# Decoder layer on one core: the load of the cross-attention context moves from GpSimd's queue to SyncE's and to an earlier place in the order

## What was changed

In the order, the stage `cross_load` leaves the middle of the iteration p = 5 (it was mingled into `sweep1(6)`) and stands at the iteration's head, behind `stacks` for pair 7 and ahead of all of `sweep2(5)` and `sweep1(6)`. The two transfers of the context, 1536 KB and 65 KB, are issued by SyncE instead of GpSimd, ahead of the weights that SyncE loads in the same stage. GpSimd has no part in the stage any more.

```diff
             if 0 < p < NP - 2:
                 put("stacks", p + 2)
+            if p == NP - NSTACK:
+                put("cross_load")
             if p == 0:
...
                 context = []
-                if p == NP - NSTACK:
-                    context = [(0, lambda: put("cross_load"))]
                 if p == NP - 2:
...
-            elif kind == "cross_load":
-                for p in range(NP - NSTACK, NP):
-                    pool.wait_ge(*stacks_landed(p))
-                engine.dma_start(context[:, 0:NFULL, :],
-                                 A["ctx"][0, 0:NFULL * P, :].rearrange("(t p) d -> p t d", p=P)).then_inc(ctx_in, 16)
-                engine.dma_start(context[0:S - NFULL * P, NFULL, :], A["ctx"][0, NFULL * P:S, :]).then_inc(ctx_in, 16)
...
                 for p in range(NP - NSTACK, NP):
                     sp.wait_ge(*stacks_landed(p))
+                engine.dma_start(context[:, 0:NFULL, :],
+                                 A["ctx"][0, 0:NFULL * P, :].rearrange("(t p) d -> p t d", p=P)).then_inc(ctx_in, 16)
+                engine.dma_start(context[0:S - NFULL * P, NFULL, :], A["ctx"][0, NFULL * P:S, :]).then_inc(ctx_in, 16)
                 load_pair(0), load_pair(1), load_out(0), load_out(1)
```

## The program it belongs to

```python
x = x + _L0_attn_ref(_layernorm(x), Wq, Wk, Wv, Wo)              # causal, 16 heads of 16, ALiBi; x is 2048 x 256
x = x + _L0_xattn_ref(_layernorm(x), ctx_1024, ctx_1024, ...)    # 16 heads of 64; ctx_1024 is 1601 x 256
x = x + _L0_ffn_ref(_layernorm(x), kernel, ...)                  # one fp8-quantised 256 x 256 product
```

## Baseline

| | |
|---|---|
| time, median of 3 runs (lowest to highest) | 1909.29 us (1903.01 to 1917.22) |
| time of the profiled execution | 1917.22 us |
| span of the profiled execution | 1915.4 us |
| busy: PE, DVE, POOL, ACT | 92%, 66%, 49%, 48% of the span |
| chain that ended last, by engine | PE 77%, DVE 16%, ACT 4%, issue 3%, DMA 0% |
| queue q0 (software, from GpSimd) | 448 packets, 1.64 MB |
| queue q1 (hardware) | 27354 packets, 30.95 MB |

### Its profile

The page is one execution under the profiler, slowest core; times in us unless marked ns, Lnnn a source line. Parts: engine busy times, 40 slices in busy tenths (PEclk is TensorE's granted clock), DMA queues, the critical chain, the costliest instruction groups (busy, mean ns, idle before and its releaser), DMA issues.

```text
span 1915.4 us, 29763 instructions
## 1 busy us (share of the span) xinstructions
PE 1765.8 (92%) x10698; PEld 887.4 (46%) x10698; DVE 1271.4 (66%) x2503; ACT 920.5 (48%) x1866; POOL 942.4 (49%) x802
## 2 busy tenths in 40 slices
PE   7989898999888999999999999999999999999983
PEld 3544444444445544445445545545545544554431
DVE  5677787777723657766656656756665665677888
ACT  2346667667765243344454454444445445444441
POOL 1000000000002366668888888888898888881111
PEclk9879999899988899999999999999999999999995
DMA  4232311341011000000000000000000000000001
GB/s 115 34 37 35 36 15 22 36 72 28 1 56 33 11 0 1 1 11 4 1 11 4 1 10 4 1 11 4 1 11 1 4 1 1 4 11 23 1 28 39
DMA packets 27948, 34.50 MB, mean 18 GB/s; under 512 B 4299, under 2 KB 25560, under 8 KB 26341
## 3 DMA queue, kind: packets, MB, share of 16 engines
q1 hardware_dynamic: 27354, 30.95, 9.0%
q0 software_dynamic: 448, 1.64, 0.2%
HBM read 14.99 MB, written 4.19 MB: 10 GB/s over the span
## 4 chain that ended last, share of the span: by engine, by line
PE 77%; DVE 16%; ACT 4%; issue 3%; POOL 0%; DMA 0%; ACTq 0%; DVEq 0%; POOLq 0%
PE psum L974 17%; PE psum L954 14%; PE psum L939 9%; DVE maxima L1247 9%; PE psum L860 8%; PE psum L772 6%; PE psum L810 4%; PE psum L835 4%; PE psum L1005 3%; PE psum L927 3%; PE psum L872 2%; PE psum L986 2%; DVE parts_room L1341 1%; DVE stack_room L1297 1%; PE psum L887 1%
## 5 line engine op out<-in xcount | busy, mean ns | idle before, releaser
L1247 DVE TENSOR_REDUCE maxima<-psum 128x1 f32<-128x400 f32 (+5 forms) x1664 | 859.1, 579 | 312.1 <-PE psum L939 213.3
L747 POOL TENSOR_TENSOR parts_room<-parts_room,weights_room 128x512 f32<-128x512 f32 (+1 forms) x565 | 705.7, 1282 | 138.2 <-ACT weights_room L1137 138.2
L1137 ACT ACTIVATE weights_room<-psum 128x512 f32<-128x512 f32 (+1 forms) x757 | 405.3, 599 | 491.0 <-PE psum L954 428.2
L1065 ACT ACTIVATE weights_room<-psum 128x512 f32<-128x512 f32 (+3 forms) x640 | 300.2, 534 | 175.4 <-PE psum L835 96.7
L954 PE MATMUL psum<-stack_room,dk_hi 64*128 64x512 f32 (+1 forms) x1408 | 266.2, 411 | 8.5 <-ACT weights_room L1137 5.1
L939 PE MATMUL psum<-k_later,stack_room 64*128 64x400 f32 (+1 forms) x896 | 243.2, 412 | 22.5 <-DVE stack_room L1297 14.6
L939 PEld LDWEIGHTS psum<-k_later,stack_room 64*128 64x128 f32 x896 | 128.7, 184 | 221.4 <-issue 121.9
L974 PE MATMUL psum<-weights_room,parts_room 128*64 128x512 f32 (+1 forms) x754 | 204.6, 610 | 0.0
L974 PE MATMUL psum<-weights_room,late_room 128*64 128x512 f32 (+1 forms) x760 | 202.2, 604 | 0.0
L1461 POOL DMA_DIRECT2D parts_room<-ctx_dram x1 | 1.3, 1281 | 394.6 <-DMA stack_room<-alibi 394.6
L835 PE MATMUL psum<-stack_room,stack_room 51*128 51x512 f32 (+3 forms) x640 | 139.7, 436 | 36.9 <-DVE maxima L1247 34.6
(11 more groups left out here) (138 smaller groups left out, 1928.8 us busy)
## 6 DMA issues: line engine op xcount, KB each, us to landing
stack_room<-parts_room SPq DMA_DIRECT2D x84, 128.0 KB
x_block<-x_dram SPq DMA_DIRECT2D x8, 512.0 KB, 4.8
x_middle<-x_block SPq DMA_DIRECT2D x4, 512.0 KB, 3.1
x_block<-x_middle SPq DMA_DIRECT2D x4, 512.0 KB, 3.9
out_dram<-x_block SPq DMA_DIRECT2D x8, 256.0 KB, 2.1
stack_room<-parts_room SPq DMA_DIRECT2D x24, 64.0 KB
parts_room<-ctx_dram POOLq DMA_DIRECT2D x1, 1536.0 KB, 7.8
stack_room<-shift_rows SPq DMA_DIRECT2D x64, 2.0 KB
```

What stands on the lines that cost most here:

```text
L747: engine.tensor_tensor(sum_[:kw, :], old[:kw, :], weights[u % NP_WEIGHTS][:kw, :], ALU.add) \
L1065: engine.activation(w_self[s % NW][:, m, 0:n], bank_of(use + m)[:, 0:n], ACT.Exp, scale=SELF_SCALE).then_inc(emptied(use + m), 1)
L1137: engine.activation(weights[u % NP_WEIGHTS][:kw, :], pair_scores[u % NSCORES][:kw, :], ACT.Exp, scale=CROSS_SCALE).then_inc(pair_exp, 1)
L1247: engine.tensor_reduce(maxima[:, p % 2, i // TB, n, i % TB, ch:ch + 1], bank_of(use + n)[:, 0:real - k0], AX.X, ALU.max) \
```

## On the chip

Run time went up by 0.58%.

| | before | after |
|---|---|---|
| median | 1912.68 us (17 runs, 1903.01 to 1923.18) | 1922.55 us (17 runs, 1911.17 to 1936.14) |
| ratio | | 1.0058, 95% interval 1.0036 to 1.0080 |
| span of the profiled execution | 1915.4 us | 1916.1 us |

The kernel became slower by 0.58%, which is 11.1 us of 1912.7 us, with an interval of 6.9 to 15.3 us. Another 21 executions of the changed kernel, which are not in the ratio, took 1914.21 to 1941.97 us, with a median of 1926.86 us. The two profiled executions are only 0.7 us apart, so the whole span of one trace says nothing here. An execution's time goes with TensorE's clock: of the runs after, the one of 1911.17 us had a mean granted clock of 0.963, the one of 1936.14 us had 0.945. The cause has to be read at the place where the change acts.

A forecast was written before the change was run, and what follows sets the result against it. The prediction took PE and DVE to bound the kernel in turn from about 405 to 445 us. ACT's stop of about 7.5 us less 3 us of slack loses some 4 us: 1909.3 + 4 = 1913 us, range 1901 to 1926 us.

The forecast's parts named there:

- The load can't start earlier, and GpSimd gains nothing: Context load: starts when the last stacks land, 422.9 us; freeing GpSimd of 1.3 us and weights about 7 us sooner worth nothing.
- SyncE blocks, issues the context in 1 to 2 us, the weights in some 7.6 us, and the "rows" transfers land about 435 us: SyncE's stream: waits from 419.4 to 422.9 us, then issues context and weights; first "rows" transfers go out about 432 us.
- ACT stops for 7.5 us at the cast that writes the buffer again: ACT at the cast of 427.45 us: stops about 7.5 us for late "rows" transfers, with the exponentials behind it.
- PE has 3 us of slack, so some 4 us are lost: PE during ACT's stop: banks and waiting weights carry it 3 us, leaving a loss of some 4 us.
- Later "rows" stages find their transfers landed: "Rows" stages after the first delayed one: their transfers have already landed.
- The way that the prediction named to the other side: Little issue time, stacks landed before SyncE is ready, ACT's stop hidden in idle time, earlier weights helping: about 1906 us.

## Afterwards

### Why the prediction was right in its direction and too low in its size

The main cause of the 11.1 us: a cast on ACT stops PE, because transfers that it has to wait for are sent late. The load of the context and the weights now stood ahead of the small "rows" transfers, which carry the row maxima out of one of two `shift_rows` buffers. SyncE waited 3 us for the last stacks and then issued 16 transfers, so the first small one left 12.2 us after SyncE had finished with the stacks, instead of 0.05 us. ACT may not write its buffer again before those transfers have landed: of the four casts around this place, the third waited for what reads the buffer of the first. While it is stuck, PE, which needs the PSUM bank that the cast must empty, stands too. With the place of the load moved alone and the context left to GpSimd, the kernel took 1928.91 us, ratio 1.0076 (1.0046 to 1.0107); with the context given to SyncE alone, at its old place, 1.0022 (0.9991 to 1.0053); with the whole change and a third buffer, so that the cast need not wait, 1.0008 (0.9976 to 1.0039).

- **The load can't start earlier, and GpSimd gains nothing:** right. The landing of the stacks releases it in both, and with the context given to SyncE alone the stretch from the second of the four casts to the fourth took 28.89 us against 28.91 us before. The weights left 5.7 us earlier on the clock of the trace before (429.36 − 5.70 us, against 429.37 us); the prediction said about 7 us, though its own terms make it about 5. Nothing hung on it.
- **SyncE blocks, issues the context in 1 to 2 us, the weights in some 7.6 us, and the "rows" transfers land about 435 us:** right. The context took 1.2 us of issuing and the rest 7.9 us. In the trace after the transfers landed at 440.3 us, in a stage that ran 5.7 us later than before (its first cast at 414.21 us, not 408.51 us), which is 434.6 us on the clock of the trace before.
- **ACT stops for 7.5 us at the cast that writes the buffer again:** right in kind and about in size. The trace after shows only 3.11 us, since in that execution the clock was at 0.50 from about 422 to 432 us, before the cast, and ACT was late itself. Without that fall the cast was due at 433.15 us (414.21 us plus the 18.94 us that lay between these casts before), 7.1 us ahead of the landing. With the place moved alone and the clock full up to the stop, the wait was 8.82 us.
- **PE has 3 us of slack, so some 4 us are lost:** this is the term that was mis-sized. PE waited 2.74 us of ACT's 3.11 us in the change, 8.46 us of 8.82 us with the place moved alone, and 11.2 us of 11.56 us when SyncE also waited for the context: a slack of 0.4 us. Banks and waiting weights were taken as 3 us of room. But the bank that the stuck cast must empty is itself in the ring of seven, and PE comes round to it fast: with the third buffer, where nothing is stuck, the transpose into that bank started at 436.45 us and the next use of the bank at 437.82 us, 1.4 us later.
- **Left out of the sum:** the clock. PE stood still, the clock fell from 2.4 to 1.2 GHz and was still low when PE started again: PE's first two steps behind the stop, the fold and the product with the values, took 1.92 and 1.86 us, against 1.01 and 0.99 us with the third buffer. What the four casts lost beyond ACT's wait was 1.7 us in both traces: 37.65 us from the second to the fourth in the change, less the 32.84 us with the third buffer and the 3.11 us of wait; and 39.42 us with the place moved alone, less the 28.91 us of before and the 8.82 us of wait. The Trainium skill, page "TensorE: Matmul & The Clock Gate", section "Part 1: The HAM clock gate", says that the gate follows how busy the engine has been lately. The stretches behind the stop with the place moved alone agree (PE busy 0.00 us of 4 at 0.50, then 3.51 us of 4 still at 0.50), but the fall between 422 and 432 us came with PE busy for 3.4 us of 4, and these counts of busy time do not explain it.
- **Later "rows" stages find their transfers landed:** right. One of the 64 casts waited for a transfer.

With 7.1 us of wait on ACT and the 1.7 us behind it the sum would have been 8.8 us, inside the measured 6.9 to 15.3 us; the forecast of 4 us was not. That is an estimate for an execution with a full clock before the cast; the trace after, with its earlier fall, shows 4.81 us at this place, and so what the whole 11.1 us is made of in each execution stays open. That the wait is what brings them is shown by the third buffer, which takes away the wait alone.

That the forecast time, 1913 us, had 1922.55 us within its range of 1901 to 1926 us is in part luck: the forecast loss was a third of the measured one, and the width came from the spread of the runs before. Of the 9.6 us between the two times, 3.4 us come from the kernel before, whose median moved from 1909.29 to 1912.68 us with more runs.

The way that the prediction named to the other side, ACT's stop hidden in its idle time, did not happen: PE's next fold needs the very bank that the cast must empty, so PE stopped with ACT, whatever idle time ACT had elsewhere.

### What to carry to other kernels

A block of transfers on one engine's stream has a price for whatever small transfer stands behind it, even if nobody is in a hurry for the data of either: ask when the source buffer of the small one is written again. Here the data of the load was needed an iteration later, and the buffer two casts later. When an engine is stuck on an instruction that reads a PSUM bank, the room of the engine that fills the banks is the work it has left until it comes round to that bank, not the number of banks: here seven banks were 1.4 us of work, and they gave 0.4 us of room. It is best read in the trace.

### What the runs showed of the hardware that was not expected

- Transfers issued by SyncE while GpSimd's load ran took longer to issue and to land, in one trace of each kernel: 14 weight and small transfers took 9.3 us (429.99 to 439.24 us) to issue against 7.9 us with both loads on SyncE, and the "rows" transfer 4.1 us to land against 2.2 us. Whether GpSimd's load is the cause is not shown.
- SyncE's wait of 3.0 us for the stacks (425.14 to 428.10 us) held up everything behind it in its stream. The Trainium skill, page "DMA: Bandwidth & Descriptors", section "Anatomy of one DMA — SWDGE (gpsimd) path", says that a wait for a semaphore is made by the issuing engine's sequencer, ahead of dispatch. The trace agrees: nothing was issued in that gap.
- The clock fell to 1.2 GHz from about 422 to 432 us in two traces (the change, and the change with a third buffer) and stayed full there in the four others, two of which had the stage in the same early place. In both, the stage began at the same time, 410.7 us, in the others at other times. It cost 3.9 us. Its cause stays open; whether such falls are why executions of one kernel differ by 20 us and more is not shown.
